# Attention: a group's reciprocal and product in four pieces, set between maxima of the next group

## What was changed

The function that inverts and multiplies is called per quarter of the columns. In stages 1 and 2 a quarter follows the maxima 10 and 11, 12 and 13, 14 and 15 of the next group; the fourth follows directly after the third, ahead of the split of the maxima. In stages 3 and 4, where there is no next group, the four quarters stand where the whole stood. The counters are raised to four per group.

```diff
-        def divide(G, pieces):
-
-            dve.wait_ge(total_done, G.n + 1)
-            wait(dve, context_made, G.n)
-            for q in range(pieces):
-                at = slice(T // pieces * q, T // pieces * (q + 1))
-                dve.reciprocal(inv_sum[:, at], psum_p[:, at]).then_inc(inv_made, 1)
-                if G.n < LAST:
-                    dve.wait_ge(raw_copied, G.n + 1)
-                    wait(dve, final_done, 2 * G.batch)
-                    dve.wait_ge(inv_made, G.n + 1)
-                    dve.tensor_tensor(context[G.half][:, at], raw[:, at], inv_sum[:, at], ALU.mult).then_inc(context_made, 1)
+        def divide(G, q):
+
+            if q == 0:
+                dve.wait_ge(total_done, G.n + 1)
+                wait(dve, context_made, KT * G.n)
+            at = times(q)
+            dve.reciprocal(inv_sum[:, at], psum_p[:, at]).then_inc(inv_made, 1)
+            if G.n < LAST:
+                dve.wait_ge(raw_copied, G.n + 1)
+                wait(dve, final_done, 2 * G.batch)
+                dve.wait_ge(inv_made, KT * G.n + q + 1)
+                dve.tensor_tensor(context[G.half][:, at], raw[:, at], inv_sum[:, at], ALU.mult).then_inc(context_made, 1)
...
                 for i in range(KT):
-                    if after.exists:
+                    if after.exists and i == 2 and before.exists:
+                        for q in range(KT):
+                            first = PEEKS[HG * i] + 2 * q
+                            maxima(after, first, min(first + 2, TILES))
+                            divide(before, q)
+                    elif after.exists:
                         maxima(after, PEEKS[HG * i], PEEKS[HG * i + HG])
...
             if after.exists:
                 split_max(after)
-            if before.exists:
-                divide(before, KT if before.n == LAST else 1)
+            if before.exists and not after.exists:
+                for q in range(KT):
+                    divide(before, q)
...
-            wait(pe, inv_made, G.n)
+            wait(pe, inv_made, KT * G.n)
```

More of the change, by code:

```diff
@@ L334, in _ @@
             at = times(q)
-            pool.wait_ge(inv_made, LAST + 1 + q)
+            pool.wait_ge(inv_made, KT * LAST + 1 + q)
             pool.tensor_tensor(context[G.half][:, at], raw[:, at], inv_sum[:, at], ALU.mult).then_inc(context_made, 1)
@@ L357, in copy_context @@
             act.wait_ge(round_done, KT * (G.n + 1))
-            wait(act, context_made, G.n)
+            wait(act, context_made, KT * G.n)
             act.activation(raw[:, :], pv[:, :], ACT.Copy).then_inc(raw_copied, 1)
@@ L548, in finish @@
             if half == 0:
-                pe.wait_ge(context_made, G.n + 1)
+                pe.wait_ge(context_made, KT * (G.n + 1))
                 pe.wait_ge(xres_in, 16 * (G.batch + 1))
@@ L602, in _ @@
         pe.wait_ge(xres_in, 16 * B)
-        pe.wait_ge(context_made, LAST)
+        pe.wait_ge(context_made, KT * LAST)
         for half, bank in enumerate(banks):
@@ L612, in _ @@
             for k in (2 * half, 2 * half + 1):
-                pe.wait_ge(context_made, LAST + 1 + k)
+                pe.wait_ge(context_made, KT * LAST + 1 + k)
                 mm = project_out(k, NG - 1, bank)
```

## What the kernel has to compute

```python
# attention: x is (16, 256, 512), 8 heads of 32, mask is (16, 512)
q = transpose(x) @ Wq.T                       # also keys and values
scores = scale * einsum('bhqd,bhkd->bhqk', qh, qh)
logits = (scores * cmask + (1.0 - cmask) * NEG) * rmask
attn = softmax(logits, axis=-1)               # row maximum, exp, sum
ctx = einsum('bhqk,bhkd->bhqd', attn, qh)
x = x + transpose(ctx @ Wo.T)
...
x = x + gru(mask, x, W_ih, W_hh, b_ih, b_hh)  # 256 steps, one after the other
```

## Baseline

| | us |
|---|---|
| time, median of 3 | 902.31 |
| the profiled execution's own time | 902.76 |
| its span on the slowest core (core 2) | 900.5 |
| TensorE busy, of the span | 859.5 |
| VectorE busy | 500.6 |
| attention, on TensorE, ends at | 120.1 |
| scores of stages 1, 2, 3 run from | 55.0, 75.1, 94.6 |
| last group's sums (psum_p, stage 4) start on TensorE at | 112.89 |
| max_hi and max_lo transfers, issue to landing | 1.6 to 2.0 |
| issue of max_lo's transfer in stage 1 | 72.86 |

### One profiled run, no edit

One profiled execution on the slowest core, in us unless ns is written; L12 is line 12 of the kernel. 1 busy time (PEld: TensorE's weight loads), 2 busy tenths in 40 slices (PEclk: granted clock), 3 DMA queues, 4 the chain that ended last, 5 costly groups with the idle time before them and its releaser, 6 DMA issues.

```text
span 900.5 us, 58565 instructions; the slowest of 8 cores (895.1 to 900.5 us)
## 1 busy us (share of the span) xinstructions
PE 859.5 (95%) x26132; PEld 681.2 (76%) x26140; DVE 500.6 (56%) x2673; ACT 430.2 (48%) x2439; POOL 195.7 (22%) x612
## 2 busy tenths in 40 slices
PE   8898989999999999999999999999999999999997
PEld 3222368888888888888888888888888888888776
DVE  2758437555555555555555555555555555555554
ACT  1245544544454545544545445544444545444453
POOL 5277821111111121111111121111111211111111
PEclk9999999999999999999999999999999999999999
DMA  8786300000000000000000000000000000000000
GB/s 133 130 188 163 104 19 10 8 4 14 5 13 5 14 5 13 16 13 5 13 4 14 4 8 11 16 14 4 13 4 14 5 14 16 13 4 13 5 5 15
DMA packets 13919, 24.20 MB, mean 27 GB/s; under 512 B 1858, under 2 KB 10722, under 8 KB 13668
## 3 DMA queue, kind: packets, MB, share of 16 engines
q1 hardware_dynamic: 13668, 20.46, 10.2%
HBM read 9.91 MB, written 1.05 MB: 12 GB/s over the span
## 4 chain that ended last, share of the span: by engine, by line
PE 68%; DVE 12%; ACT 5%; issue 2%; ACTq 0%
PE zn_sums L982 34%; PE r_sums L982 29%; DVE turned L899 4%; DVE turned_n L904 3%; ACT z_triples L860 3%; PE gi_sum L957 3%; DVE states L918 3%; DVE turned_z L906 2%; PE gi_sum L963 1%; ACT h_triples L863 1%; PE y_turned L975 0%; ACT L844 0%; PE y_turned L963 0%; ACT y_rows L838 0%; DVE y L740 0%
## 5 line engine op out<-in xcount | busy, mean ns | idle before, releaser
L982 PE MATMUL zn_sums<-whh,states 128*2 128x128 f32 x16384 | 545.7, 273 | 0.7 <-issue 0.2
L982 PEld LDWEIGHTS zn_sums<-whh,states 128*2 128x2 f32 x16384 | 414.5, 85 | 37.1 <-DVE states L918 1.5
L982 PE MATMUL r_sums<-whh,states 128*2 128x128 f32 x8192 | 319.2, 273 | 21.7 <-DVE states L918 19.5
L982 PEld LDWEIGHTS r_sums<-whh,states 128*2 128x2 f32 x8192 | 196.6, 85 | 90.8 <-DVE states L918 81.5
L787 POOL COPY h_triples<-states 128x4 f32<-128x4 f32 x512 | 97.1, 190 | 645.3 <-DVE states L918 645.3
L899 DVE STREAM_TRANSPOSE turned<-r_sums 128x64 f32<-128x64 f32 x256 | 67.9, 265 | 250.7 <-PE r_sums L982 250.7
L855 ACT ACTIVATE r_and_gi<-turned 128x4 f32<-128x4 f32 x256 | 44.8, 175 | 278.7 <-DVE turned L899 278.7
L860 ACT ACTIVATE z_triples<-turned_z 128x4 f32<-128x4 f32 x512 | 106.3, 208 | 109.3 <-DVE turned_z L906 109.3
L918 DVE TENSOR_TENSOR_SCAN states<-z_triples,h_triples 128x12 f32<-128x12 f32 x512 | 93.8, 183 | 88.8 <-ACT h_triples L863 62.7
L904 DVE STREAM_TRANSPOSE turned_n<-zn_sums 128x64 f32<-128x64 f32 x512 | 135.8, 265 | 3.3 <-PE zn_sums L982 3.0
L906 DVE STREAM_TRANSPOSE turned_z<-zn_sums 128x64 f32<-128x64 f32 x512 | 106.6, 208 | 0.0
(11 more groups left out here) (95 smaller groups left out, 418.0 us busy)
## 6 DMA issues: line engine op xcount, KB each, us to landing
wih<-in_wih SPq DMA_DIRECT2D x4, 768.0 KB, 5.2
whh<-in_whh SPq DMA_DIRECT2D x4, 768.0 KB, 5.9
keys<-q_hi SPq DMA_DIRECT2D x12, 128.0 KB, 3.8
qrys<-q_hi SPq DMA_DIRECT2D x12, 128.0 KB, 4.0
even_seeds<-seed_rows SPq DMA_DIRECT2D x16, 96.0 KB
odd_seeds<-seed_rows SPq DMA_DIRECT2D x16, 96.0 KB
x_proj<-in_x SPq DMA_DIRECT2D x4, 256.0 KB, 3.2
keys<-q_mid SPq DMA_DIRECT2D x8, 128.0 KB, 4.4
```

The source lines that it names most:

```text
L982: mm = pe.matmul(bank[DK * j:DK * j + B, 0:PAIR], states[:, t, k // PC, :, k % PC, 2], whh[:, k, j, at:at + PAIR], start=False, stop=(k == ...
```

## A guess before measuring

TensorE was taken to run the attention's matmuls almost without gaps, the change acting where VectorE meets it. 2.9 + 4.1 + 0.6 = 7.6 us gave 909.9, taken as 909.8 us, range 906.5 to 911.8.

## On the chip

Slower: a run takes 1.2% more time than it did.

With the change the kernel takes 912.93 us (median of 5 runs, 911.37 to 916.4) against 902.41 (5 runs, 901.97 to 903.76): ratio 1.0117, 95% interval 1.0100 to 1.0133, 10.5 us slower. Six executions in the whole study, of this kernel, of others and of the one before, in which the cores of one die ran at a lower clock than the other's and took 940 us or more, are left out of all comparisons. The profiled execution took 911.37 us, its span is 909.5.

A forecast was written before the change was run, and what follows sets the result against it.

The forecast's parts named there:

- right in direction: Whole kernel: slower 0.94, within 0.2% 0.03, faster 0.03.
- The step on the order: VectorE's split some 4.7 us later: next scores 4.3 later, net 2.9, after group 1's stage; about 4.1 after group 2's.
- The wait that the change removes: TensorE's wait at the next stage's third peek, at 78.40: its 1.41 us is gained.
- the price of a product quarter: On VectorE: a product quarter takes 0.3 to 0.45 us, a piece with its 0.85 reciprocal about 1.25, four 5.0.
- the sum: Attention and the GRU behind it: 2.9 + 4.1 + 0.6 = 7.6 us more, 909.9.
- The step on the stage of group 3: Stage 3: three reciprocals wait behind the first quarter product, end near 113.5; last group's sums come 0.6 us later.

## Looking back

### Why the prediction was wrong in size and right in direction

The prediction said slower, by 7.5 us (909.8, range 906.5 to 911.8); it was 10.5 (912.93), and 9.8 when the same kernel was measured again.

The main cause is the one it named: the reciprocal and the product moved in front of the split of the next group's maxima into two bf16 parts, and the next stage's scores need that split. With the rest of the loss taken out (the inverse kept in PSUM, so that no product waits for GpSimd's adds; the reciprocals of group 2 ahead of its products; TensorE's waits filled with spare matmuls) the kernel was 5.35 us slower, 906.64 against 901.29, and every core needed 64.49 us from the matmuls that sum the first group's exponentials to the GRU's first matmul, where before it needed 58.69: 5.8 more. With the undivided work moved in front of the split, and no cut at all, it was 9.9 us slower; with the four pieces left behind the split 2.5 us. So the loss follows the place far more than the cut. The cut itself made VectorE's work longer: four reciprocals held it 0.73 us longer than the whole one.

Step by step:

- The step on the order, that the next stage's scores start 4.3 us later in stage 1 (2.9 net of the wait gained) and 4.1 in stage 2, 7.0 together, was over-sized. The order by itself cost 2.12 and 3.68 us, 5.8 together. Counted from the first of the stage's last six maxima, the split came after 8.67 us instead of 4.26 where no product met an add, so 4.41 later and not 4.7; the next scores came after 11.34 instead of 7.62, so 3.72 later, because the transfer had 0.69 us of slack and not 0.4: max_lo's landed 1.7 us after its issue, where the prediction reckoned with up to 2.0. The wait that the change removes, 1.41 us, did go.
- The step that failed first is the price of a product quarter, "0.3 to 0.45" us. It quartered the durations 1.00 and 1.85 of the whole product. A reciprocal and a product that met nothing cost 1.26 us, as reckoned (about 1.25). Of the four in stage 1 two took 0.29 and two 1.26 and 1.18, because they began while GpSimd added up exponentials and ended 0.15 us behind its add. With the inverse in PSUM all took 0.29 us, and the two stages fell from 23.90 and 20.81 to 22.05 and 20.21 us: 2.45 us that the sum did not have. Of these, 1.95 are the products' own; the other 0.5 came on the cores whose clock had fallen, where the add began later and the fourth product of the first stage met nearly all of it. The whole product held this wait already: on core 2 all three of the kernel before, of 1.85, 1.08 and 1.00 us, ended 0.56 us behind the end of an add. The wait does not shrink with the piece, for it is set by what is left of the add's 1.26 us. The Trainium skill, "SBUF — State Buffer", section "SBUF: two separate sides", says that VectorE with two SBUF inputs and a GpSimd instruction that reads SBUF exclude each other for a whole instruction; the two product ends 0.15 us behind the adds agree.
- The step on the stage of group 3, that reciprocals wait behind the first product and the last sums come 0.6 us later, had the mechanism and half of the size: 1.23 us. A reciprocal and a product took 1.29 us a piece (0.95 and 0.29, with small gaps), the first product 0.60, again ending 0.16 us behind an add, and the sums began 0.15 us behind the last reciprocal. With the four reciprocals ahead of the products the stage was back at 14.0 us.
- TensorE's clock was left out. With the waits filled by spare matmuls every core kept it at 1.00 and needed 67.63 to 67.73 us from the first sums to the GRU, 9.0 more than before: 5.80 for the order, 1.95 for the products and 1.23 for the stage of group 3. Without them, behind new waits of 1.5 to 2.4 us, TensorE fell to 1.2 GHz: in each of the change's two profiled executions five of the eight cores lost the 0.5 us of the fourth product, and some cores up to 3.0 us more (71.17 against 68.18), not the same cores each time. The kernel with filled waits was 8.45 us slower instead of 9.8 to 10.5, so an estimate of the clock's part is 1.3 to 2.1 us; the runs compared were not measured side by side. The metric is the slowest core, and the cores differ for other reasons as well: in the change's profiled execution the slowest (909.5 us) was one with 68.18, and when it was measured again one with 71.17.
- That the number came as near as 3 us is in part luck: the order was reckoned 1.2 us too dear, which hid a part of the 2.45, the 0.63 and the clock that the sum lacked.

What stays open is which of the waits lowers the clock in a given execution: in one execution of the change a wait of 2.38 us did it on one core and not on another.

### What to carry to other kernels

Before work is moved into an engine's gap, ask what stands behind that gap: here VectorE's idle time lay in front of a short instruction on which the next stage's transfer and scores waited, and most of what was put before it was paid (the split 4.41 us later, the scores 3.72), while the wait it was to remove was worth 1.41 us. When two rows show one instruction at 1.00 and at 1.85 us, look for what it waited for before dividing it: here it was GpSimd's add, even the 1.00 held some of that wait, and each piece that met an add paid anew. A wait that a change adds to TensorE can have a price of its own behind it if the granted clock falls, here up to 3.0 us on a core, and with eight cores one that falls can be the one that sets the time.

### What the runs showed of the hardware that was not expected

- A product of 128x128 fp32 values on VectorE with both operands in SBUF took 0.29 us alone and up to 1.39 when it began inside a GpSimd add of 1.26, and ended 0.15 us behind the add; with one operand in PSUM it took 0.29 us inside the adds.
- A wait of TensorE of 1.55 us was followed by the lower clock, 2 us after it ended: matmuls of 128x512 bf16 then took 0.63 us instead of 0.38, and the stage 2.05 us longer. Behind nearly the same wait (1.54 us) another core kept its clock in the same execution. With the inverse in PSUM the clock fell on three cores behind a wait of 1.17 to 1.18 us, and five cores kept 1.00 in that stretch.
- A reciprocal of 128x128 took 0.95 us, one of 128x512 3.33 to 3.36, and a 128x128 one written back to PSUM in place 0.96: no dearer than into SBUF. Four of 128x128 back to back took 3.39.
